# Wide one-hots of four tiles, node numbers in PSUM, and tiles laid out two groups ahead

### Which function is being tuned?

```python
h = relu(layernorm(x))
q = (h[src] @ qW), k = (h[dst] @ kW), v = (h[dst] @ vW)      # 4 heads of 24
exp_s = exp(clip(sum_d(q * k), -10, 10))                      # per edge and head
w = exp_s / (segment_sum(exp_s, src)[src] + 1e-8)
x = x + h + segment_sum(w * v, src)
h = relu(layernorm(x))
g = segment_sum((h @ W_gcn)[src] * dinv[src] * dinv[dst], dst) + b_gcn   # dinv = deg ** -0.5
x = x + mish(g + h @ W_lin + b_lin)
```

### What does the change do?

The one-hot arrays change their order from (tile, node) to (node, tile), and one VectorE operation over 128 x 4 elements writes the one-hots of four tiles. Its first operand holds every node number four times; it lies in PSUM, written by four TensorE transposes, and in SBUF (`iota4`) for the first one-hots and for the iterations in which the PSUM bank is used for other things. The keys get a bf16 copy. ScalarE lays out the tiles of group G0 + 2 at the end of the turn of group G0, behind the widening copy; before, it laid out those of G0 + 1 right behind the exponentials. TensorE and ScalarE read the one-hots with a step of four elements. The rest of the diff makes room: `stage` is smaller, and the loops of VectorE are cut at other iterations.

```diff
--- before.py
+++ after.py
@@ -165,6 +165,7 @@
         rows = sb("rows", [P, GROUPS, 2 * P], I32)
         rows_f = rows[:, :, :].bitcast(F32)
         key_l = sb("key_l", [P, NTP])
+        key_b = sb("key_b", [P, NTP], BF16)
         partner = sb("partner", [P, NTP], I32)
         node_i = sb("node_i", [P, NT], I32)
         base1 = node_i[:, :].bitcast(F32)
@@ -221,15 +222,19 @@
         dinv = sb("dinv", [P, NS])
         minus_dinv = sb("minus_dinv", [P, NS])
 
-        stage = sb("stage", [P, 2, UNIT, D])
+        stage = sb("stage", [P, D])
         centre = sb("centre", [P, NS])
         hT = sb("hT", [D, 2, P])
-        low_hot = sb("low_hot", [P, GRP, P], BF16)
-        bkt_hot = sb("bkt_hot", [P, GRP, NS], BF16)
+        low_hot = sb("low_hot", [P, P, GRP], BF16)
+        bkt_hot = sb("bkt_hot", [P, NS, GRP], BF16)
+        iota4 = sb("iota4", [P, P, GRP], BF16)
+        iota_w = sb("iota_w", [P, GRP, P], BF16)
+        quarter = sb("quarter", [P, 1])
+        quarter_i = sb("quarter_i", [P, 1], I32)
 
         turned = [gotf[:, n * LANE:(n + 1) * LANE].rearrange("p (h c) -> p h c", h=2) for n in range(2)]
         hot = sb("hot", [P, 4, GRP, P])
-        hot_b = sb("hot_b", [P, 4, GRP, P], BF16)
+        hot_b = sb("hot_b", [P, 4, P, GRP], BF16)
 
         kv_stage = hot[:, :, :, :].rearrange("p a t n -> p (a t n)")[:, 0:PER * 2 * D].rearrange(
             "p (b w) -> p b w", w=2 * D)
@@ -248,8 +253,9 @@
         psC = [ps("psC0"), ps("psC1")]
         exps = [psB[n][:, GRP * D:GRP * D + GRP * HEADS] for n in range(2)]
         psD = ps("psD")
-        iota_ps = psD[:, P:P + NS]
         psE = ps("psE")
+        iota_flat = psE[:, 0:2 * P].bitcast(BF16)
+        iota_ps = iota_flat.rearrange("p (n t) -> p n t", t=GRP)
         row_bank = [psE, psA[0], psA[1]]
         partner_bank = [psB[0], psB[1], psB[0]]
 
@@ -346,6 +352,8 @@
         s_prod = sem("query_key_products")
         s_red = sem("scores_summed")
         s_score = sem("scores_clipped")
+        s_iota4 = sem("node_numbers_in_psum")
+        s_iota_read = sem("node_numbers_of_psum_read")
         s_exp = sem("exponentials")
         s_weight = sem("exponentials_as_columns")
         s_msg = sem("messages_made")
@@ -655,7 +663,7 @@
                 ins.then_inc(s_tiles, 1)
 
             def attention(i, first, last=False):
-                slots = load_slots(i * TPI + GRP, TPI)
+                slots = load_slots(i * TPI + 2 * GRP, TPI)
                 for g in range(GPI):
                     p = g % 2
                     G0 = i * GPI + g
@@ -668,14 +676,13 @@
                     nc.scalar.activation(msg[:, p, :, D:MSG],
                                          score[:, p, :].rearrange("p (t h) -> p t h", h=HEADS),
                                          ACT.Exp).then_inc(s_weight, 1)
-                    if not (last and g == GPI - 1):
-                        lay_out(1 - p, G0 + 1, slots[g * GRP:(g + 1) * GRP], first and g == 0)
-
                     act.wait_ge(s_hotp, G0 + 3)
 
                     act.wait_ge(s_q, G0 + 1)
                     nc.scalar.copy(hotT[:, p, :], turned_hot[p]).then_inc(s_hotT, 1)
                     widen((g + 2) % 4, G0 + 2, first and g < 2)
+                    if not (last and g >= GPI - 2):
+                        lay_out(p, G0 + 2, slots[g * GRP:(g + 1) * GRP], False)
 
             def widen(place, G0, first):
 
@@ -683,7 +690,7 @@
                 if not first:
 
                     act.wait_ge(s_part[0], G0 - (GPI - 1))
-                nc.scalar.copy(hot[:, place, :, :], hot_b[:, place, :, :]).then_inc(s_wide, 1)
+                nc.scalar.copy(hot[:, place, :, :], hot_b[:, place, :, :].rearrange("p n t -> p t n")).then_inc(s_wide, 1)
 
 
             for u in range(2):
@@ -713,7 +720,9 @@
                 nc.scalar.copy(pair1[:, c0:c1, 1], psE[:, 0:c1 - c0]).then_inc(s_partner1, 1)
 
             act.wait_ge(s_slot0, 2)
-            lay_out(0, 0, load_slots(0, GRP), True)
+            places = load_slots(0, 2 * GRP)
+            for n in range(2):
+                lay_out(n, n, places[n * GRP:(n + 1) * GRP], True)
             attention(0, True)
             list_rows_to_float()
             with act.Fori(1, SECOND - 2) as i:
@@ -784,7 +793,7 @@
 
                 if not first:
                     act.wait_ge(s_sT, b)
-                nc.scalar.copy(stage[:, 0, 0, :], H[:, bass.ds(b, 1), :].rearrange("p a d -> p (a d)")
+                nc.scalar.copy(stage[:], H[:, bass.ds(b, 1), :].rearrange("p a d -> p (a d)")
                                ).then_inc(s_sstage, 1)
                 act.wait_ge(s_sT, b + 1)
                 if not first:
@@ -939,7 +948,7 @@
 
                 pe.wait_ge(s_hot[0], G0 + 1)
                 for j in range(GRP):
-                    mm = nc.tensor.transpose(turned_hot[g % 2][:, j * P:(j + 1) * P], hot_b[:, g, j, :], ident_b[:])
+                    mm = nc.tensor.transpose(turned_hot[g % 2][:, j * P:(j + 1) * P], hot_b[:, g, :, j], ident_b[:])
                 mm.then_inc(s_hotp, 1)
 
             regs = [pe.alloc_register(f"tile_bucket{j}") for j in range(TPI)]
@@ -974,7 +983,7 @@
 
                     pe.wait_ge(s_hots, G0 + 1)
                     for j in range(GRP):
-                        mm = nc.tensor.matmul(psD[:, 0:NS], low_hot[:, j, :], bkt_hot[:, j, :],
+                        mm = nc.tensor.matmul(psD[:, 0:NS], low_hot[:, :, j], bkt_hot[:, :, j],
                                               start=False, stop=False, skip_group_check=True)
                     mm.then_inc(s_degmm, 1)
                     pe.wait_ge(s_msg, G0 + 1)
@@ -991,6 +1000,14 @@
             pe.wait_ge(s_tiled, 1)
             pe.wait_ge(s_partner0, len(ROW_PARTS))
             nc.tensor.matmul(psD[:, 0:NS], zero_b[:], zero_b[:, 0:NS], start=True, stop=False, skip_group_check=True)
+            def turn_iota():
+
+                for n in range(GRP):
+                    mm = nc.tensor.transpose(iota_flat[:, n * P:(n + 1) * P], iota_w[:, n, :], ident_b[:])
+                mm.then_inc(s_iota4, 1)
+
+            pe.wait_ge(s_edge0, len(ROW_PARTS))
+            turn_iota()
             turn_hot(0, 0)
             turn_hot(1, 1)
             queries(0, load_buckets(LEAD, GRP), 0)
@@ -1008,6 +1025,7 @@
                     mm = nc.tensor.transpose(psE[:, at:at + T], list_rows_f[0:T, g, 1:2 * P:2], ident[0:T, 0:T])
                 mm.then_inc(s_lrowT, 1)
 
+            pe.wait_ge(s_iota_read, 1)
             turn_list_rows(0)
             attention(SECOND, False)
             turn_list_rows(1)
@@ -1034,6 +1052,8 @@
                 pe.wait_ge(s_kept, 2 + m)
                 nc.tensor.matmul(psE[:, 0:HT], shift_w[side, :], begun[1][side, m * HT:(m + 1) * HT], start=True, stop=True
                                  ).then_inc(s_tile[0], 1)
+            pe.wait_ge(s_kept, 4)
+            turn_iota()
             with pe.Fori(SECOND + 7, ITERS) as i:
                 attention(i, False)
 
@@ -1121,7 +1141,7 @@
                         pe.wait_ge(s_sstage, b + 1)
                         if not (first and g == 0):
                             pe.wait_ge(s_shT, b)
-                        nc.tensor.transpose(psA[0][0:D, 0:P], stage[:, 0, 0, :], ident[:]).then_inc(s_sT, 1)
+                        nc.tensor.transpose(psA[0][0:D, 0:P], stage[:], ident[:]).then_inc(s_sT, 1)
                     if skip and g % 2 == 1:
                         pe.wait_ge(s_shT, b + 1)
                         if not (first and g == 1):
@@ -1158,6 +1178,11 @@
             nc.vector.tensor_scalar(ident[:], diff[:], 0.0, None, ALU.is_equal)
             nc.vector.tensor_scalar(ident_b[:], diff[:], 0.0, None, ALU.is_equal)
             nc.vector.tensor_copy(iota_b[:], iota_n[:])
+            nc.vector.tensor_copy(iota4[:], iota_n[:].rearrange("p (n t) -> p n t", t=1).to_broadcast([P, P, GRP]))
+            v.link(nc.vector.tensor_scalar(quarter_i[:], lane_i[:], GRP.bit_length() - 1, None, ALU.arith_shift_right))
+            v.link(nc.vector.tensor_copy(quarter[:], quarter_i[:]))
+            for n in range(GRP):
+                nc.vector.tensor_scalar(iota_w[:, n, :], ones[:], quarter[:, 0:1], float(n * P // GRP), ALU.mult, ALU.add)
 
             for lev in range(ACROSS + 1):
                 ins = nc.vector.tensor_scalar(sign_i[:, lev:lev + 1], lane_i[:, 0:1], lev, 1, ALU.arith_shift_right,
@@ -1406,8 +1431,7 @@
                 dve.wait_ge(s_flag, 1)
             v = v0
 
-            v.link(nc.vector.tensor_copy(iota_ps, iota_n[:, 0:NS]))
-            nc.vector.memset(key_l[:, NT:NTP], float(2 * P))
+            nc.vector.memset(key_b[:, NT:NTP], float(2 * P))
             dve.wait_ge(s_act0, len(CHUNKS))
 
             for part, (g0, g1) in enumerate(ROW_PARTS):
@@ -1420,15 +1444,23 @@
                 turned_keys = row_bank[part][:, 0:at.stop - at.start].bitcast(I32)
                 v.link(nc.vector.tensor_scalar(node_i[:, at], turned_keys, NODE_BITS, ANY_NODE,
```

(68 more changed lines are left out.)

### What did one profiled run look like?

The page is one execution under the profiler, slowest core; times in us unless marked ns, Lnnn a source line. Parts: engine busy times, 40 slices in busy tenths (PEclk is TensorE's granted clock), DMA queues, the critical chain, the costliest instruction groups (busy, mean ns, idle before and its releaser), DMA issues.

```text
span 2452.5 us, 44834 instructions
## 1 busy us (share of the span) xinstructions
PE 1411.7 (58%) x7749; PEld 1257.2 (51%) x7750; DVE 1611.3 (66%) x6604; ACT 856.0 (35%) x2683; POOL 1598.6 (65%) x1695
## 2 busy tenths in 40 slices
PE   0255677777777777878777645444554444344443
PEld 0133577666667766777776544444443333333332
DVE  9999778787878877888888544444444344334344
ACT  8752356666656544555555300000002200020002
POOL 0000677777777777777774277777777777777774
PEclk9966566766666666777777555555555555555555
DMA  2011322222222222222221211111111111111112
GB/s 58 2 47 47 86 79 79 79 78 78 78 79 79 80 80 80 79 79 79 79 79 44 54 39 39 39 39 40 39 39 40 39 40 39 39 40 39 39 39 65
DMA packets 91727, 140.65 MB, mean 57 GB/s; under 512 B 41200, under 2 KB 64112, under 8 KB 91664
## 3 DMA queue, kind: packets, MB, share of 16 engines
q0 software_dynamic: 67120, 124.14, 19.0%
q1 hardware_dynamic: 23552, 14.73, 2.0%
q10 hardware_dynamic: 992, 1.14, 0.1%
HBM read 128.85 MB, written 11.05 MB: 57 GB/s over the span
## 4 chain that ended last, share of the span: by engine, by line
POOL 35%; issue 21%; DVE 21%; ACT 8%; PE 6%; ACTq 4%; DVEq 3%; DMA 1%; POOLq 0%; SPq 0%
POOL arena L506 31%; DVE arena L1207 4%; DVE arena L1208 4%; DVE sums L1445 4%; ACT arena L653 3%; POOL arena L491 3%; PE psC L987 2%; ACT src_i L697 2%; ACTq L647 2%; PE psB L957 2%; DVE low_hot L1468 1%; DVE hot_b L1463 1%; DVE dst_i L1516 1%; DVEq L1437 1%; DVE src_i L1497 1%
## 5 line engine op out<-in xcount | busy, mean ns | idle before, releaser
L506 POOL DMA_INDIRECT arena<-g_table,pair x832 | 787.9, 947 | 321.2 <-issue 318.1
L491 POOL DMA_INDIRECT arena<-kv_table,partner x832 | 789.4, 949 | 253.5 <-issue 244.0
L1116 PE MATMUL psC<-arena,hot 128*128 x1760 | 441.2, 433 | 577.1 <-SPq L434 551.0
L1116 PEld LDWEIGHTS psC<-arena,hot 128*128 128x128 f32 x1760 | 391.8, 329 | 632.3 <-issue 632.3
L1445 DVE TENSOR_TENSOR sums<-sums,psC 128x100 f32 (+1 forms) x1760 | 442.9, 252 | 408.2 <-PE psC L1116 312.1
L987 PE MATMUL psC<-dst_i,hot 128*128 128x100 f32 x1760 | 358.1, 368 | 133.7 <-DVE dst_i L1516 132.4
L987 PEld LDWEIGHTS psC<-dst_i,hot 128*128 128x128 f32 x1760 | 313.0, 268 | 155.5 <-issue 134.6
L957 PE MATMUL psB<-Q,hotT 128*128 x1768 | 353.4, 366 | 54.6 <-DVE src_i L1480 52.9
L957 PEld LDWEIGHTS psB<-Q,hotT 128*128 128x128 f32 x1768 | 324.9, 275 | 68.9 <-issue 67.4
L653 ACT COPY arena<-arena 128x192 f32 x880 | 244.1, 348 | 125.4 <-issue 85.3
L1429 DVE TENSOR_SCALAR hot<-iota_n,key_l 128x128 f32<-128x128 f32 x880 | 200.5, 300 | 111.5 <-issue 111.5
(11 more groups left out here) (228 smaller groups left out, 1640.0 us busy)
## 6 DMA issues: line engine op xcount, KB each, us to landing
arena<-kv_table,partner POOLq DMA_INDIRECT x832
arena<-g_table,pair POOLq DMA_INDIRECT x832, 2.4
kv_table<-hot SPq DMA_DIRECT2D x10, 480.0 KB, 2.9
g_table<-arena SPq DMA_DIRECT2D x10, 240.0 KB, 2.3
out_x<-arena SPq DMA_DIRECT2D x3, 576.0 KB
list<-pair ACTq DMA_DIRECT2D x1, 832.0 KB, 3.4
rows<-list SPq DMA_DIRECT2D x1, 768.0 KB, 5.1
out_x<-arena SPq DMA_DIRECT2D x1, 528.0 KB
```

What stands on the lines that cost most here:

```text
L491: nc.gpsimd.indirect_dma_start(out=kv_ring[:, n % RING, :], out_offset=None, in_=table, in_offset=bass.IndirectOffsetOnAxis(ap=partner[:, ...
L506: nc.gpsimd.indirect_dma_start(out=ring[:, n % RING, :], out_offset=None, in_=table, in_offset=bass.IndirectOffsetOnAxis(ap=pair1[:, n, 1: ...
L1116: mm = nc.tensor.matmul(psC[p][:, j * D:(j + 1) * D], hot[:, g, j, :], row, start=True, stop=True)
```

### What were the times without the change?

| what | value |
|---|---|
| time, median of 3 runs (range) | 2450.13 us (2448.64 to 2450.38) |
| profiled execution, its own time | 2454.6 us |
| its span | 2452.5 us |
| busy: PE / DVE / ACT / POOL | 1411.7 / 1611.3 / 856.0 / 1598.6 us |
| L491, gathers of the attention stage | 832, 949 ns mean, 789.4 us busy, idle before them 253.5 us |
| L506, gathers of the convolution | 832, 947 ns mean, 787.9 us busy, 2.4 us from issue to landing |
| L653, layout copies on ACT | 880, 348 ns mean |
| L1468, `low_hot` on DVE | 880, 275 ns mean |
| L1463, `hot_b` on DVE | 880, 282 ns mean |
| L686, widening copy on ACT | 222, 617 ns mean |
| granted TensorE clock, 900 to 1100 us and 1200 to 1300 us | 0.71 and 0.74 of full |

### What did the forecast say?

The gathers were taken to bound the attention stage. The tail's terms put the normalisation at 1322.4 us instead of 1333.48, 11 us earlier; less 1.5 us for new constants, this gave 2441 us, range 2431 to 2452.

### What happened to the run time?

About level: a run takes 0.41% less time than it did.

| | before | after |
|---|---|---|
| time, median of 5 runs each (range) | 2450.38 us (2448.64 to 2453.7) | 2441.43 us (2439.37 to 2442.59) |
| profiled execution, its own time / span | 2454.6 / 2452.5 us | 2441.64 / 2439.7 us |
| busy: PE / DVE / ACT / POOL | 1411.7 / 1611.3 / 856.0 / 1598.6 us | 1348.3 / 1462.2 / 850.7 / 1597.9 us |
| first and last gather of the attention stage start | 266.3, 1308.0 us | 267.4, 1308.6 us |
| normalisation starts | 1333.48 us | 1322.01 us |

The ratio of the times is 0.9959, 95% interval [0.9948, 0.9970]: 9.0 us less. The five executions of before include the three behind the median of 2450.13 us above. The spans differ by 12.8 us; part of that is that the profiled execution of before was 4.2 us above its median.

A forecast was written before the change was run, and what follows sets the result against it.

The forecast's parts named there:

- The limit: Attention stage: GpSimd's 832 gathers, 1.254 us each, set the pace; only the 25 us tail before the normalisation can shrink.
- Late, not starved: End of the attention stage: the old compute lagged the gathers, with 4.73 us of gathers per group and TensorE repeating in 4.32.
- The step that failed: Attention group: moving the layout copy (1.11 us) and merging eight one-hot operations into two brings it clearly below 4.73 us.
- 0.7 us at most: VectorE: claimed time of one wide one-hot of 512 elements, scaled from 0.56 us for 384; four narrow ones took 0.80.
- The terms of the tail: Attention stage's end: last gather 1308.0, landing 2.4, layout 1.1, one and a half groups 6.5, multiply to normalisation 4.4: 1322.4 us.
- Landing: Attention stage's tail: the last gather, at 1308.0 us, takes 2.4 us to land before its layout.
- One and a half groups: Attention stage's tail after the last layout: 6.5 us of group work, because layout now runs two groups ahead.
- From the multiply to the normalisation: Attention stage's end: 4.4 us from the last message multiply to the start of the normalisation.
- Start-up: Ahead of the sort: new constants on VectorE cost an estimated 1.5 us, taken off the gain.
- The other side: TensorE's weight loads and ScalarE's widening copy: 8-byte-step reads add 0.7 us to the 4.32 us group, giving about 2500 us.

### Why was the prediction right, and where its reasoning was not?

I forecast 2441 us (2431 to 2452) and 2441.43 us was measured, 9.0 us under the 2450.38 us before.

**The main cause.** The gain comes from ScalarE's layout copy, 1.11 us per group, leaving the loop that ran from one query-key product over scores, clip, exponential and layout copy to the next product. That loop took 4.12 to 4.16 us in the kernel before, which left too little under the 4.73 us of gathers per group: in the first half of the stage ScalarE's counting passes between iterations of four groups came on top, and an iteration took 19.76 us against 19.0 us of gathers; in groups 116 to 140, where VectorE makes the tables of the second layer, it took 22.0 us. The loop doesn't hang on TensorE's clock: it took 4.13 us at a granted clock of 0.50 and at 1.00. With the copy moved behind the widening copy and two groups ahead, and nothing else changed, the kernel took 2436.9 us where before took 2450.2 us (ratio 0.9946, interval 0.9930 to 0.9963), and in a second measurement 2439.0 us against 2450.6 us. The other half, the wide one-hots, with the copy left in its old place, took 2457.7 us (ratio 1.0027, interval 1.0016 to 1.0038), 7 us more than before. The copy's new place and its lead of two groups were changed together; neither was tried alone.

**The limit.** I said that the gathers of GpSimd, 1.254 us each, set the pace, that only the tail behind the last gather can shrink, and that hardly any of the work removed per group comes through. Right, and shown twice. With 148.8 us of unused work put back on VectorE the changed kernel took 2437.9 us, no more than without it. With every fourth gather left out from the 65th on it took 2296.8 us, and its attention stage ended 140.9 us earlier. The tail from the start of the last gather to the normalisation went from 25.5 to 13.5 us.

**Late, not starved.** I said that the old compute ended the stage late. It did, though my numbers couldn't say why: 4.32 us per group is less than the 4.73 us of gathers. I had read the 4.32 us as TensorE's pace at its lower clock, but the 4.13 us at either clock say that it was the pace of the loop over VectorE and ScalarE. The reasons for the delay, the 7.29 us of the first group of an iteration and the 22.0 us of an iteration beside the tables of the second layer, weren't in my sum. In the trace of before, the layout ran 39.6 us behind the gathers at the worst and 16.6 us at the last group; in the kernel after 4.1 us. The 12.5 us between the last two are the 11.5 us by which the normalisation came earlier, but for 1 us, of which 0.6 us is the later start of the last gather.

**The step that failed.** I counted both halves as shortening the group, with eight narrow one-hots turned into two wide ones of "0.7 us at most" (0.56 us for 384 elements scales to 0.75 us for 512, so the bound was also worked out wrong). The wide one took 0.417 us, less than the 0.80 us of four narrow ones, and yet it helped nothing: by itself it made the loop from product to product 0.14 us longer (4.26 against 4.12 us), since the clip of the scores, which the loop passes through, stood behind one narrow one-hot and now stands behind all four at once. The time saved fell where VectorE waits anyway: for the layout copy, 1.27 us in one turn of the loop.

**The terms of the tail.** Their sum gave 1322.4 us for the start of the normalisation, measured 1322.01 us, but two terms were off and nearly cancelled. Landing was put at 2.4 us; the last layout copy began 4.13 us after the last gather started (1312.69 - 1308.56). Other copies began as little as 2.7 us after their last gather; why this one took longer the traces don't show. "One and a half groups", 6.5 us, was too long: from the end of that copy (1312.69 + 1.26) to the last message multiply at 1317.11 took 3.2 us. The product of the last group began 0.6 us behind the copy, at 1314.54, and only 2.6 us passed from it to that multiply, with no layout copy in between. TensorE's granted clock was 1.00 from 1314 to 1322 us; what it gave isn't separated. From the multiply to the normalisation 4.9 us passed, put at 4.4. The new place of the copy has a price here: ScalarE works in order, so while it waited for the last rows the exponential of the group before, whose scores were clipped by 1310.86, stood behind it until 1313.85. In the profile of the second measurement of the same kernel a gather took 949 ns in the median instead of 946, the last one started at 1311.6 us, and the normalisation came at 1325.01 us, so agreement to 0.4 us is partly luck.

**Start-up.** The new constants on VectorE ahead of the sort were put at 1.5 us; VectorE began to make the sort's keys at 9.44 us instead of 8.19, and the first gather started at 267.4 us instead of 266.3.

**The other side.** That the reads with a step of 8 bytes would add 0.7 us to a group did not happen. The widening copy went from 617 to 660 ns, the four degree matmuls at full clock from 0.27 to 0.35 us, and the four transposes stayed at 0.39 us.

### What carries over to other kernels?

When a stage has a producer that never pauses, work out how far behind it the consumer is at every step; only what is left at the end counts, and a ring hides the rest as long as it isn't full. Look then for the loop through several engines that sets the consumer's pace: moving one 1.11 us copy out of it was worth all, and taking 149 us of work off the busiest compute engine nothing. Where small operations are merged into a wide one, check what stood between them: the operation that a loop waits for may now stand behind all of them.

### What did the runs show of the hardware that was not expected?

A VectorE comparison of bf16 with one operand in PSUM ran as fast as with both in SBUF. The line of `low_hot` in the kernel after (min/median/max ns), where `psE` is PSUM and `iota` SBUF:

```profile
L1519 DVE TENSOR_TENSOR low_hot<-psE,low_b x188: 414/417/419, 277.8 to 1316.2; 128x512 bf16<-128x512 bf16 x188
...
L1519 DVE TENSOR_TENSOR low_hot<-iota,low_b x32: 413/418/475, 792.0 to 942.1; 128x512 bf16<-128x512 bf16 x32
```

417 ns for 512 elements is less than the 556 ns of the f32 product over 384, and `bkt_hot` over 200 elements took 358 ns with its PSUM operand in f32 (before) and 253 ns with it in bf16 (after). The Trainium skill, "VectorE: DVE Perf Modes", section "The perf-mode tier table (the rule you actually need)", gives such an operation 2x with bf16 in SBUF, with which the 418 ns agree, and its table gives 1x with any operand in PSUM, which the 417 ns contradict; here the measurement decides. The same section's text behind the table caps an operand in PSUM at 2x and only f32 at 1x, and with that the 417 ns agree.

With the node numbers in SBUF the gathers on GpSimd were a little slower: 962 ns each from 795 to 940 us in the kernel after, against 946 ns from 500 to 645 us; with the narrow one-hots and only the layout copy moved, 952 and 947 ns. That is about 2 us over the 116 gathers of that stretch, on the path that now sets the end. The other kernels with the wide one-hots had means of 954 to 968 ns in that stretch, and those with the narrow ones (before, and a second measurement with only the copy moved) 949 and 948 ns. Whether the operand's place is the cause wasn't tried.

TensorE's granted clock from 300 to 1300 us was 0.66 with the wide one-hots alone, 0.69 before, 0.72 after and 0.75 with only the copy moved, with nearly the same matmuls. In the second measurement the last two both had 0.73. The kernels that the gathers pace had the higher clock (0.72 to 0.75). What part of the difference is cause, and what part follows from the new rhythm of the matmuls, these runs don't separate.
